# Spreading the output projection and moving the next chunk's projections between the two halves of a recurrence chunk

### What does this kernel compute?

```python
xk = x_prev + mix_k * (x - x_prev)      # xv, xr likewise
k = xk @ Wk.T;  v = xv @ Wv.T;  sr = sigmoid(xr @ Wr.T)
# step t of the scan, per channel, state (p, q, o)
no = max(o, u + k_t)
A, Bc = exp(o - no), exp(u + k_t - no)
out_t = (A * p + Bc * v_t) / (A * q + Bc)
no2 = max(w_exp + o, k_t)
A2, B2 = exp(w_exp + o - no2), exp(k_t - no2)
p, q, o = A2 * p + B2 * v_t, A2 * q + B2, no2
...
x = x + (sr * out) @ Wo.T
```

### What was edited?

The projections of the next chunk are now written after the first half of the recurrence, ahead of the second half, and their drains wait for the recurrence of the chunk before. The output projection is split by 128 tokens: each half's is written behind that half, with two PSUM banks for each (0 and 1, 6 and 7), so that its two groups run without an addition between them. The additions to the residual of the first half come after the second half, those of the second half after the mixed inputs of the next turn. The first write of a half waits for the output projection of the same tokens of the chunk before alone.

```diff
             def kvr_mms(ch):
                 slot = ch % 2
                 TE.wait(V, lerp_v[ch])
-                S.wait(V, wkv_vdone.get(ch - 1, 0))
+                S.wait(V, wkv_vdone.get(ch - 2, 0))
...
+            def wo_mms(ch, tsub):
+                pr = tsub % 2
+                banks = (0, 1) if pr == 0 else (6, 7)
+                TE.wait(V, vdone_sub[(ch, lws_needed[tsub])])
+                TE.wait(V, pair_guard[pr])
+                for cw in range(NCW):
+                    bank = banks[cw % 2]
+                    for ct in range(NCT):
+                        inst = nc.tensor.matmul(
+                            psum(bank, CW),
+                            ap2(rwk, ct * ACH + tsub * P, P),
+                            ap2(woT, ct * C + cw * CW, CW),
+                            start=(ct == 0), stop=(ct == NCT - 1))
+                    TE.inc(inst)
+                wo_te2[(ch, tsub)] = TE.c
+
+            def wo_evac(ch, tsub):
...
+                V.wait(TE, wo_te2[(ch, tsub)])
+                for cw in range(NCW):
+                    bank = banks[cw % 2]
+                    V.inc(nc.vector.tensor_add(
+                        ap2(xres, ti * C + cw * CW, CW),
+                        ap2(xres, ti * C + cw * CW, CW),
+                        psum(bank, CW)))
+                pair_guard[pr] = V.c
+
             for ch in range(NACH):
                 if ch + 1 < NACH:
                     kvr_lerp(ch + 1)
-                k_sb = k_sl[ch % 2]
+                if (ch - 1, NTSUB - 1) in wo_te2:
+                    wo_evac(ch - 1, NTSUB - 1)
...
                 V.wait(S, sig_done[ch])
+                emitted_kvr = not (ch + 1 < NACH)
+                next_t = 0
                 for lw in range(NLW):
...
-                    V.wait(TE, wo_te.get(ch - 1, 0))
+                    for t_ in range(ko // P, min(NTSUB - 1,
+                                                 (ko + LWc - 1) // P) + 1):
+                        V.wait(TE, wo_te2.get((ch - 1, t_), 0))
...
-                wkv_vdone[ch] = V.c
-                if ch + 1 < NACH:
-                    kvr_mms(ch + 1)
-                TE.wait(V, wkv_vdone[ch])
-                for tsub in range(ACH // P):
-                    ti = (ch * ACH) // P + tsub
-                    for cw in range(NCW):
-                        bank = 6 + cw
-                        TE.wait(V)
-                        for ct in range(NCT):
-                            inst = nc.tensor.matmul(
...
-                        TE.inc(inst)
-                        V.wait(TE)
-                        V.inc(nc.vector.tensor_add(
...
+                    vdone_sub[(ch, lw)] = V.c
+                    if not emitted_kvr:
+                        kvr_mms(ch + 1)
+                        emitted_kvr = True
+                    while next_t < NTSUB and lws_needed[next_t] <= lw:
+                        wo_mms(ch, next_t)
+                        next_t += 1
+                wkv_vdone[ch] = vdone_sub[(ch, NLW - 1)]
+                for t_ in range(NTSUB - 1):
+                    wo_evac(ch, t_)
+            wo_evac(NACH - 1, NTSUB - 1)
+            V.wait(V)
```

More of the change, by code:

```diff
@@ L796, in attn @@
             kvr_mms(0)
+            NTSUB = ACH // P
+            vdone_sub = {}
+            wo_te2 = {}
+            pair_guard = {0: 0, 1: 0}
+            lws_needed = [min(NLW - 1, ((t + 1) * P - 1) // LWc)
+                          for t in range(NTSUB)]
+            def wo_mms(ch, tsub):
[14 more added lines that the diff above has]
+            def wo_evac(ch, tsub):
+                pr = tsub % 2
+                banks = (0, 1) if pr == 0 else (6, 7)
+                ti = (ch * ACH) // P + tsub
+                V.wait(TE, wo_te2[(ch, tsub)])
[6 more added lines that the diff above has]
+                pair_guard[pr] = V.c
             for ch in range(NACH):
```

### What did one profiled run look like?

How to read it: one execution, slowest core, us unless ns; L and a number is a source line. 1 busy time by engine, 2 the same in 40 slices (tenths; PEclk the granted TensorE clock), 3 DMA queues, 4 the chain that set the end, 5 groups by cost and what they waited for, 6 DMA issues and landing times.

```text
span 9093.1 us, 50208 instructions; the slowest of 8 cores (8974.9 to 9093.1 us)
## 1 busy us (share of the span) xinstructions
PE 3497.0 (38%) x15884; PEld 1556.7 (17%) x15884; DVE 2661.8 (29%) x2722; ACT 1360.2 (15%) x1961; POOL 714.8 (8%) x596
## 2 busy tenths in 40 slices
PE   0001463224353464223363554223463545222464
PEld 0000121111121221121121221121121212121121
DVE  1221302552311202553312112554302122454302
ACT  2320110121010110121110201121110201121110
POOL 0100110001010100001010101000110101000110
PEclk9999797667787888667797888666797878666797
DMA  9895243202324243202233243301233232401243
GB/s 222 275 235 140 80 119 87 43 0 74 86 90 129 77 117 90 59 0 65 81 95 117 87 120 88 70 0 46 86 109 111 83 111 89 87 0 37 81 119 97
DMA packets 1008142, 842.26 MB, mean 93 GB/s; under 512 B 637968, under 2 KB 900112, under 8 KB 988176
## 3 DMA queue, kind: packets, MB, share of 16 engines
q1 hardware_dynamic: 969744, 620.94, 26.2%
q0 software_dynamic: 12800, 100.67, 3.9%
q10 hardware_dynamic: 25344, 117.45, 3.2%
HBM read 536.89 MB, written 167.77 MB: 77 GB/s over the span
## 4 chain that ended last, share of the span: by engine, by line
PE 33%; DVE 26%; DMA 21%; ACT 9%; SPq 6%; issue 4%; another core or an unknown queue 0%; DVEq 0%; ACTq 0%; POOL 0%; POOLq 0%
PE psA L533 11%; PE psA L540 10%; DMA dslab<-scr_dT 9%; PE psA L635 7%; SPq L60 5%; PE psA L781 4%; DVE s2v L574 3%; ACT gate_w L549 3%; DMA scr_hq<-hqb 3%; ACT u_w L552 3%; DVE hqi L602 2%; DVE hqb L605 2%; PE psA L893 1%; SPq L61 1%; DVE xkb L762 1%
## 5 line engine op out<-in xcount | busy, mean ns | idle before, releaser
L635 PE MATMUL psA<-dslab,hqT 128*128 128x512 bf16 x4096 | 1094.3, 420 | 1947.4 <-DMA dslab<-scr_dT 1945.6
L533 PE MATMUL psA<-gslab,xqT 128*128 128x512 bf16 x4096 | 1003.0, 389 | 1520.8 <-DMA uslab<-scr_uT 878.0
L558 POOL TENSOR_TENSOR hbuf<-gate_w,u_w 128x512 f16<-128x512 f32 x512 | 648.6, 1267 | 6911.5 <-ACT u_w L552 6911.5
L540 PE MATMUL psA<-uslab,xqT 128*128 128x512 bf16 x4096 | 975.0, 381 | 0.0
L635 PEld LDWEIGHTS psA<-dslab,hqT 128*128 128x128 bf16 x4096 | 402.5, 105 | 2638.4 <-issue 2338.0
L533 PEld LDWEIGHTS psA<-gslab,xqT 128*128 128x128 bf16 x4096 | 379.2, 99 | 2119.3 <-issue 1745.2
L781 PE MATMUL psA<-xkb,wkT 128*128 128x256 bf16 x1024 | 166.8, 341 | 1254.9 <-ACT k_sb L788 757.2
L574 DVE TENSOR_REDUCE s2v<-hbuf 128x4 f32<-128x16384 f16 x16 | 275.5, 17217 | 1275.7 <-POOL hbuf L558 1275.7
L647 DVE SCALAR_TENSOR_TENSOR xres<-psA,dsc,xres 128x1024 f32<-128x1024 f32 x64 | 77.8, 1278 | 1921.7 <-PE psA L635 1921.7
L549 ACT ACTIVATE gate_w<-psA,gsc 128x512 f32<-128x512 f32 x512 | 351.9, 687 | 1758.5 <-PE psA L540 1758.3
L540 PEld LDWEIGHTS psA<-uslab,xqT 128*128 128x128 bf16 x4096 | 403.8, 99 | 494.6 <-issue 19.8
(11 more groups left out here) (216 smaller groups left out, 3246.7 us busy)
## 6 DMA issues: line engine op xcount, KB each, us to landing
gslab<-scr_gT SPq DMA_DIRECT2D x128, 1024.0 KB, 5.5
uslab<-scr_uT SPq DMA_DIRECT2D x128, 1024.0 KB, 8.0
dslab<-scr_dT SPq DMA_DIRECT2D x512, 256.0 KB, 3.0
scr_hq<-hqb ACTq DMA_DIRECT2D x64, 1024.0 KB, 3.9
wbat<-Wd POOLq DMA_DIRECT2D x8, 2048.0 KB, 64.9
xres<-x SPq DMA_DIRECT2D x4, 4096.0 KB, 13.1
mbat<-Wd SPq DMA_DIRECT2D x8, 2048.0 KB, 10.7
mbat<-Wg SPq DMA_DIRECT2D x8, 2048.0 KB, 22.5
```

The lines of the kernel that those rows point to most:

```text
L533: inst = nc.tensor.matmul(psum(bk_g, IW), ap2(xqT[alt], ct * TTILE + sub * P, P), ap2(gslab[sb_], ct * IW, IW), start=(ct == 0), stop=(ct ...
L540: inst = nc.tensor.matmul(psum(bk_u, IW), ap2(xqT[alt], ct * TTILE + sub * P, P), ap2(uslab[sb_], ct * IW, IW), start=(ct == 0), stop=(ct ...
L558: G.inc(nc.gpsimd.tensor_mul(ap2(hbuf, sub * II + iw * IW, IW), gate_w[sb_][:], u_w[sb_][:]))
L635: inst = nc.tensor.matmul(psum(sub * NCW + cw, CW), ap2(hqT[hb], sub * P, P), ap2(dslab[hb], cw * CW, CW), start=(ic == 0), stop=(ic == NI ...
```

### What were the times without the change?

| what | value |
|---|---|
| time, median of 2 runs | 9098.28 us (9086.42 to 9110.15) |
| the profiled execution | 9094.72 us, span of its slowest core 9093.1 us |
| spans of the 8 cores | 8974.9 to 9093.1 us |
| busy: PE, DVE, ACT, POOL | 38%, 29%, 15%, 8% of the span |
| mean granted TensorE clock, slowest core | 0.797 |
| share of the chain that ended last | PE 33%, DVE 26%, DMA 21%, ACT 9% |
| of it L781 (k, v, r matmuls), L893 (output projection), L762 (mixed inputs) | 4%, 1%, 1% |

### Did it help?

Run time went down by 2.6%.

The changed kernel takes 8851.62 us (median of 11 runs, 8788.79 to 8916.17) against 9083.94 us before (median of 10 runs, 9052.74 to 9135.61). The ratio is 0.9739, with a 95% interval of 0.9708 to 0.9771, so the change wins 237 us (1 - 0.9739, times 9083.94), between 208 and 265 us.

The account below looks back on a forecast made before the run. The time mix was taken as bound by recurrence, projections and output projection in series. Gains of 19.5 us a chunk, 234 us in 12, plus 32 us at quarter ends made 266 us: 8832 us, 8 times in 10 between 8790 and 8885.

Parts of the forecast that it names:

- The main cause: Time mix, after each chunk's recurrence: 34.2 us with VectorE nearly idle come off the chain in 12 chunks.
- What the drains give back: Second half of a chunk: 24 drains ahead of its exponentials on in-order ScalarE delay the first exponential, 13.0 us lost.
- A chunk: Each of the 12 time-mix chunks with a successor: net gain of 19.5 us, 234 us in all.
- The 1.3 us in the sum for a table load: Start of a chunk's first half: it no longer opens with a table load, 1.3 us won.
- The four additions: On VectorE in each chunk with a successor: four additions of 0.69 us with their waits stay, about 3.0 us.
- The last stretch of a quarter: Output projection in each quarter's last chunk: 16.0 us falls to about half, 8 us won, 32 us in four quarters.
- The way to no gain: Projections stay at the lower clock, 43 us instead of 23.7; kernel some 9060 us; 0.08 for within 2%.

### Why was the prediction right, and where its sum was 4 us a quarter too high?

The prediction was 8832 us, a gain of 266 us; measured were 8851.62 us and a gain of 237 us (208 to 265). The direction and the mechanism held.

**The main cause.** In the kernel before, VectorE's recurrence stopped for 34.2 us after each chunk while TensorE did the next chunk's k, v and r projections and then the output projection. The change puts both beside the recurrence, and the time mix of one quarter of the tokens (four chunks) falls from 458.8 to 396.2 us (medians of 8 cores), 62.6 us; the other three quarters won 63.5, 62.8 and 63.0 us. Three parts of it were timed apart. The output projection alone, split by halves with its additions deferred, wins 31.8 us. Letting the drains of the projections start at ScalarE's last work instead of the end of the recurrence wins 16.0 us on top (16.2 by itself, from the kernel before). Moving the projections between the two halves adds 14.8 us to both.

**What the drains give back: right.** The prediction took 13.0 us a chunk as lost, because ScalarE works in order and the 24 drains stand ahead of the second half's exponentials. In the trace the first exponential comes 20.07 us after that half's start, before 7.29: 12.8 us (16.4 in the chunk before it, whose projections ran at a granted clock of 0.75 instead of 0.90). VectorE's work ahead of that exponential took 7.2 us in both kernels, so it was not slower beside TensorE. With the r projection, its 8 drains and their matmuls, moved behind the first two exponentials, the delay was 3.8 us and the ratio to the kernel before 0.9629 instead of 0.9739. The Trainium skill, page "TensorE: Matmul & The Clock Gate", section "Architectural detail: the array is 16× 32×32, not 1× 128×128", says that ScalarE's and VectorE's queues are strictly first in, first out; the trace agrees, with an exponential whose inputs were ready at 1892.9 us starting at 1905.78, after the last drain and a table load of 1.28 us.

**A chunk: right where the clock was that of before.** A net gain of 19.5 us was predicted for each of the 12 chunks with a successor. On core 4 the first two chunks fell from 114.1 and 113.3 us to 93.9 and 93.1 us, 20.2 us each. On core 0 they went from 113.9 and 113.2 to 96.3 and 96.9 us, because there most of the projections ran at a granted clock of 0.81 and the stage took 26.7 and 27.2 us instead of 23.6. The 1.3 us in the sum for a table load that a chunk's first half no longer opens with came as predicted in the second and third chunk: from the start of the first half to that of the second it is 32.4 us instead of 33.7.

**The four additions: the step that failed.** The sum left the four additions to the residual on VectorE at 3.0 us in each of those 12 chunks. Where the mixing of the next inputs stands between the output projection and its addition they cost 2.6 us (1.28 and 1.29 us for two each). The third chunk of a quarter is followed by the last one, which has no inputs to mix, so its second pair of additions waits 5.37 us for 16 matmuls begun only at the end of the recurrence. That chunk won 13.9 us on core 4 (113.1 to 99.2), 6 us less than its neighbours. With that addition put behind the next half the time mix fell by another 4.3 us a quarter, 17 us in four. Taken off the predicted 266 us it leaves 249, and four quarters of 62.6 are 250. That the two meet so closely is in part chance: on core 0 the last chunk of the quarter, from the start of its recurrence, won 10.4 us (82.8 to 72.4) where 8 were predicted, 1.3 of them by a table load that the sum counted in the first chunk, which still has it, while the two chunks at a clock of 0.81 won 17.6 and 16.3 us instead of 19.5.

**The last stretch of a quarter: right.** The output projection at a quarter's end was to fall from 16.0 us by half, 8 us won; it takes 7.5 us now.

**The way to no gain: excluded.** The prediction's strongest counter-case had the projections fall to the lower clock throughout. They start after a pause of 26 us, slowly at first as before, and then run at the higher one: in the third chunk of core 0 the granted clock was 0.90 over the stage, as before, and 1.00 from 1888 to 1895 us.

### What carries over to other kernels?

Matmuls that are moved beside other work are still drained by another engine, in order: price what then stands behind those drains before counting the move as free, and look for the places in the draining engine's idle time where the drains fit. Here ScalarE had idled about 12 us ahead of each of the second half's first two pairs of exponentials (11.98 and 11.49 us in the kernel before); with 16 of the 24 drains in the first pause and 8 in the second the time mix of a quarter took 24.9 us less than the change's 396.2. When results are collected later "under" some other work, check the loop's last turn, where that work is missing. And a wait that names a later event than it needs can cost as much as a reordering wins: letting the drains wait for the recurrence of one chunk earlier, one number in one wait, was 16 us of 459.

### What did the runs show of the hardware?

The granted clock had a value that was not expected: 0.81 over 9.0 us in which TensorE was busy throughout (1793 to 1802 us on core 0), between the lower level (0.50, 1.2 GHz, as from 2082.2 to 2085.7 us in the kernel before) and the full 2.4 GHz. Eight matmuls then took 1.05 us from drain to drain, against 0.87 at 1.00. The Trainium skill, page "TensorE: Matmul & The Clock Gate", section "Seeing it yourself", describes a third state beside the two, a current limit that holds a die at 13/16 of the clock (0.8125); the size agrees with the 0.81 here. On core 2 of the same die the same stage ran at 1.00 (1772 to 1780 us of its own span); whether at the same moment, the traces do not tell. What set it off no run here shows. In the four quarters of core 0 it cost the time mix little: 402.7, 400.0, 394.4 and 393.7 us, the first two with the 0.81.

How many matmuls run slowly after a pause differed from chunk to chunk. With the output projection put back behind both halves, TensorE idled 27.3 us ahead of it in each of the first three chunks of core 4, and one, three and two of its four short groups of 8 matmuls ran slowly (VectorE waited 3.83 or 3.93 us for such a group, 2.14 for the others). In the last chunk of a quarter in the kernel before, after a pause of 67.63 us, three of the four took 3.57 us and the fourth 1.89. What decides the number these runs do not show.
